# Splitting the last third of W2 on Pool in a gated cross-attention and expert block

**Profiler page.** The page is one execution under the profiler, slowest core; times in us unless marked ns, Lnnn a source line. Parts: engine busy times, 40 slices in busy tenths (PEclk is TensorE's granted clock), DMA queues, the critical chain, the costliest instruction groups (busy, mean ns, idle before and its releaser), DMA issues.

```text
span 448.6 us, 9499 instructions
## 1 busy us (share of the span) xinstructions
PE 422.0 (94%) x3565; PEld 342.4 (76%) x3565; DVE 316.8 (71%) x812; ACT 229.5 (51%) x454; POOL 190.4 (42%) x276
## 2 busy tenths in 40 slices
PE   1696999999999999999999999999999998999995
PEld 1685798865998679966999679976899668866963
DVE  4668978799848669484757669485767569495692
ACT  3556668961696046831586045930586136713620
POOL 7424205007740576043650576133750566058250
PEclk9999999999999999999999999999999999999999
DMA  8889020100130004100221003100110002000101
GB/s 279 280 289 277 9 65 2 46 2 1 51 99 6 1 1 107 47 2 1 62 55 39 1 1 107 45 5 0 45 40 7 1 1 83 1 0 1 43 1 47
DMA packets 19676, 24.19 MB, mean 54 GB/s; under 512 B 12120, under 2 KB 12344, under 8 KB 19112
## 3 DMA queue, kind: packets, MB, share of 16 engines
q1 hardware_dynamic: 19192, 17.22, 14.2%
q10 hardware_dynamic: 432, 6.30, 3.7%
HBM read 19.31 MB, written 3.67 MB: 51 GB/s over the span
## 4 chain that ended last, share of the span: by engine, by line
PE 82%; DVE 10%; ACT 4%; issue 2%; DMA 1%; POOL 1%; DVEq 0%; ACTq 0%
PE bank L1507 21%; PE bank L1509 21%; PE bank L1508 21%; PE bank L1518 4%; PE bank L1486 3%; DVE w_slots L971 2%; PE bank L1551 2%; PE bank L1537 2%; PE bank L1557 1%; PE bank L1501 1%; DVE probs L1077 1%; DVE top L1074 1%; PE bank L1495 1%; DMA x_sb<-x 1%; ACT w_slots L704 1%
## 5 line engine op out<-in xcount | busy, mean ns | idle before, releaser
L1507 PE MATMUL bank<-hT,w_slots 128*128 128x224 f16 x384 | 99.4, 259 | 0.0
L1509 PE MATMUL bank<-hT,w_slots 128*128 128x224 f16 x384 | 99.4, 259 | 0.0
L1508 PE MATMUL bank<-hT,w_slots 128*128 128x224 f16 x384 | 99.4, 259 | 0.0
L1507 PE MATMUL bank<-w_slots,act 128*112 128x512 f16 x192 | 72.9, 380 | 0.0
L1508 PE MATMUL bank<-w_slots,act 128*112 128x512 f16 x192 | 72.8, 379 | 0.0
L1509 PE MATMUL bank<-w_slots,act 128*112 128x512 f16 x192 | 72.8, 379 | 0.0
L635 POOL TENSOR_TENSOR b_sum<-b_sb,coef 112x512 f32<-112x512 f32 x15 | 15.6, 1039 | 122.2 <-DVE coef L1122 122.2
L913 ACT ACTIVATE h<-x,ln_r 112x512 f32<-112x512 f32 x16 | 13.0, 813 | 100.6 <-POOL ln_r L672 100.6
L648 POOL TENSOR_TENSOR probs<-probs,sum_rec 112x512 f32<-112x512 f32 x31 | 32.0, 1063 | 38.6 <-DVE sum_rec L1088 38.6
L641 POOL TENSOR_TENSOR b_sum<-b_sum,b_part 112x512 f32<-112x512 f32 x30 | 40.1, 1338 | 2.4
L1507 PEld LDWEIGHTS bank<-hT,w_slots 128*128 128x128 f16 x384 | 38.7, 101 | 0.3 <-issue 0.3
(11 more groups left out here) (227 smaller groups left out, 982.6 us busy)
## 6 DMA issues: line engine op xcount, KB each, us to landing
w_slots<-w ACTq DMA_DIRECT2D x2, 3072.0 KB, 11.5
x_sb<-x SPq DMA_DIRECT2D x8, 448.0 KB, 3.7
xr<-x SPq DMA_DIRECT2D x8, 448.0 KB, 5.5
out<-y SPq DMA_DIRECT2D x7, 448.0 KB, 3.3
ctx_sb<-ctx_rows SPq DMA_DIRECT2D x32, 64.0 KB, 3.7
VB<-v_sb SPq DMA_DIRECT2D x128, 4.0 KB, 1.8
w_slots<-wq SPq DMA_DIRECT2D x1, 1024.0 KB, 6.3
w_slots<-wo SPq DMA_DIRECT2D x1, 1024.0 KB, 8.8
```

Source lines behind the costliest of these rows:

```text
L1507: t.matmul(dst, left(0), right(0), start=i == 0, stop=False)
L1508: t.matmul(dst, left(0), right(1), start=False, stop=False)
L1509: last = t.matmul(dst, left(1), right(0), start=False, stop=i == len(pairs) - 1)
```

**Old kernel.**

- time, median of 3: 450.74 us (450.72 to 452.32)
- the profiled execution's own time: 450.33 us
- its span: 448.6 us
- TensorE matmul busy: 422.0 us (94%)
- VectorE busy: 316.8 us (71%)
- ScalarE busy: 229.5 us (51%)
- Pool busy: 190.4 us (42%)
- granted TensorE clock: 1.00 (the full 2.4 GHz)

**Task.**

```python
x = x + tanh(g_xattn) * attention(layernorm(x), ctx, ctx, w_q, w_k, w_v, w_out, mask)
h = layernorm(x)
gate_scores = softmax(concat(h, modality_ratio) @ gate_w + gate_b)      # (b, s, 3), the best two are kept
pre = einsum("bsd,edf->ebsf", h, w1) + b1[:, None, None, :]             # w1: 3 x 512 x 512
act = stack([tanh(pre[0]), gelu(pre[1]), silu(pre[2])])
expert_out = einsum("ebsf,efd->ebsd", act, w2) + b2[:, None, None, :]   # w2: 3 x 512 x 512
moe = sum over the two best experts, chosen by row 0 of each sequence, of top_val * expert_out
out = x + tanh(g_ffn) * moe
```

**Patch.** For chunks 28 to 31, ScalarE's rounding and VectorE's subtraction are gone. Pool scales the four chunks in place, as soon as it has written `on_root` in the second turn; then, for each chunk, it copies the scaled chunk to f16 over slot c, once VectorE's splits have read what stood there, and subtracts that top from the scaled chunk. The down products of the third expert wait for Pool's fourth subtraction.

```diff
+        LAST_PART = W2 + (NE - 1) * KC
...
                 if turn.second:
+                    pool.wait_ge(scales_ready, 4)
+                    for c in range(LAST_PART, CHUNKS):
+                        g.tensor_tensor(w_slots[:, c + AHEAD, :], w_slots[:, c + AHEAD, :],
+                                        scale_of(c).broadcast_to([P, DM]), ALU.mult).then_inc(w_scaled, 1)
+                    for c in range(LAST_PART, CHUNKS):
+                        pool.wait_ge(w_lo, c - AHEAD + 1)
+                        pool.wait_ge(w_scaled, c - LAST_PART + 1)
+                        g.tensor_copy(w_split[:, c, 0, :], w_slots[:, c + AHEAD, :]).then_inc(w_top, 1)
+                        pool.wait_ge(w_top, c - LAST_PART + 1)
+                        g.tensor_tensor(w_split[:, c, 1, :], w_slots[:, c + AHEAD, :], w_split[:, c, 0, :],
+                                        ALU.subtract).then_inc(w_rest, 1)
                     pool.wait_ge(b2_loaded, 16)
...
-                if turn.second:
-                    round_weights(W2 + 2 * KC, CHUNKS, 4)
...
-                if turn.second:
-                    split_weights(W2 + 2 * KC, CHUNKS)
...
                     if u == 0:
-                        pe.wait_ge(w_lo, W2 + (e + 1) * KC)
+                        pe.wait_ge(w_lo, W2 + min(e + 1, NE - 1) * KC)
+                        if e == NE - 1:
+                            pe.wait_ge(w_rest, KC)
```

More of the change, by code:

```diff
@@ L305, in flamingo_block @@
         w_lo = sem("w_lo")
+        w_scaled = sem("w_scaled")
+        w_top = sem("w_top")
+        w_rest = sem("w_rest")
         gate_weights = sem("gate_weights")
```

**Effect.** The edit cost 0.58% of the run time.

| | before | after |
|---|---|---|
| time, median of 12, same chip | 451.54 us (450.42 to 452.37) | 454.32 us (452.69 to 455.29) |
| ratio | | 1.0058, 95% interval 1.0044 to 1.0072 |
| span of the profiled execution | 448.6 us | 450.7 us |
| matmul / VectorE / ScalarE / Pool busy | 422.0 / 316.8 / 229.5 / 190.4 us | 423.8 / 318.9 / 227.1 / 203.5 us |

The change made the kernel 0.58% slower. The executions of both kernels lie in two groups, those of before at 450.4 to 451.1 us and at 452.0 to 452.4, those of after at 452.7 to 452.8 and at 454.3 to 455.3, so a median carries a little of how many fell in which: the medians of the two lower groups differ by 2.0 us, those of the upper groups by 2.4. The lowest times, 450.42 and 452.69, differ by 2.27 us, the spans by 2.1. VectorE lost four splits (2.73 us together) and was busy 2.1 us longer.

The account below looks back on a forecast made before the run. The matmul engine was taken to bound the second turn. A wait of about 3 us less the 0.74 us gap gave 2.2 us at full contention, taken as 1.8 us: 452.5 us predicted, range 450.2 to 454.3.

Parts of the forecast that it names:

- What bounds the place: Second turn: the matmul engine bounds the kernel; the most to win is its 0.74 us gap before the output projection.
- Pool has the time: Pool, idle for 20.04 us before 100.68, fits four scalings and eight more operations, ending near 99, before their product.
- The price on VectorE: Two activation splits took 1.27 us with Pool idle, 2.71 us with Pool working from 102.92: 0.7 us more each.
- The size of it: Pool's copies and subtractions run beside three weight splits and two activation splits: five operations at 0.7 us, 3.5 us.
- The chain of small operations before the splits: VectorE's small operations before the splits: some 0.5 to 1 us more, called a guess.
- The wait and the sum: Activation splits end near 98.6, the third down product waits about 3 us; less the 0.74 us gap, 2.2 us.
- full contention: Pool's copies and subtractions all slow VectorE: 2.2 us net; near zero if the copies do not contend; 1.8 taken.
- The way to the other side: Pool's half-precision copies leave VectorE alone, no product waits, only the gap closes: 450.0 us; no chance of its own given.
- The chances: Whole kernel: faster by over 0.5% 0.05, within 0.5% 0.57, slower by over 0.5% 0.38.

**Why the prediction was right, and where steps were off.**

The kernel became slower by 0.58% because Pool's copies and subtractions run at the same time as VectorE's operations with two SBUF sources and hold them up, until TensorE waits 2.65 us for VectorE's split of an expert's activations (from f32 into two f16 halves) in a stretch in which it does not stop when that Pool work is left out. The number that shows it is the time from Pool's last operation ahead of the changed work (`on_root`, at 80 us) to the start of the output projection in the same turn: 21.65 us before, 23.58 after. With Pool's twelve new operations left out it was 20.74 us; with them put back on buffers that nothing else touches it was 23.65, and the whole kernel went from 0.9975 to 1.0067 of the time before.

1. **What bounds the place.** That TensorE bounds the second turn and that all there is to win is its gap of 0.74 us before the output projection was right. Without the moved work anywhere, the projection starts 0.9 us sooner, 21.65 to 20.74 us. The gap is worth 0.90 us and not 0.74: it is counted from the end of a matmul, 0.38 us after its start, and in a running stream the next matmul starts after 0.22 us.
2. **Pool has the time.** The step said that an idle Pool can do the twelve operations before their results are needed. Right: it finished at 100.17 us, near the 99 that was said, and the products that need its halves came at 108.98. Pool's own end never mattered. An engine that is free is not yet an engine whose work is free.
3. **The price on VectorE.** The step said that VectorE's splits get longer beside Pool's work. It was read in the trace of before from two pairs of operations of one line and shape, 1.27 us while Pool was idle and 2.71 us while it worked (since 100.68 us, and not only from 102.92 as the step has it). The same shows after: the two activation splits took 2.52 us and not 1.27. The Trainium skill, page "SBUF — State Buffer", section "SBUF: two separate sides", says of the pair of ports that the two engines share that it is "an **exclusive lock**, not a bandwidth split", held for the whole instruction; one case of it is a VectorE operation with two SBUF inputs against a Pool operation that reads SBUF. The trace agrees: the VectorE operation on two columns that took 0.15 us before took 1.13, up to the end of Pool's 1.16 us subtraction, while the operations with a PSUM source beside Pool's scalings kept their 1.16 us.
4. **The size of it.** The step took 0.7 us for each of five operations, three weight splits and two activation splits, 3.5 us in all. That was too much: the group of four weight splits and the group of two activation splits grew by 1.25 us each, 2.50 us together. Only four operations got longer, and by 0.6 us on average: two weight splits took 1.10 and 1.64 us instead of 0.75, the activation splits 1.03 and 1.57 instead of 0.68. The engines take turns, so one weight split went ahead of the first copy that was due beside the splits, and Pool also pays (copies 0.61 to 1.07 us, subtractions 1.16 to 1.48). The chain of small operations before the splits, guessed at 0.5 to 1 us, cost 1.20 us (its end, from 90.68 to 92.03, less 0.15 us by which the turn began later). Together 3.7 us instead of 4 to 4.5.
5. **The wait and the sum.** The activation splits ended at 98.47 us (98.6 was said) and the third down product waited 2.65 us (about 3). The sum took the 0.74 us gap off and had 2.2 us for full contention; with the 0.90 us that the gap is worth it would have been nearer 2.1. The contention was full, and the projection moved by 1.93 us, the end of the trace by 2.0 (counted from the same operation). That the 1.8 us of the forecast comes so near is in part luck: 2.2 was cut to 1.8 for the chance that the copies do not contend, which they do, and 2.2 was itself too much by 0.3 us. The way to the other side, that the copies would leave VectorE alone, is not what happens: copies alone, without subtractions, stretched the weight splits from 2.74 to 3.44 us.
6. **The chances.** A time within 0.5% of the kernel before had the largest share, 0.57, and the ratio, 0.58%, came out just over it, where the share was 0.38. The sum took 1.8 us where the spans show 2.1, and 0.5% is 2.25 us. The median of 454.32 us stands 0.02 us above the end of the range, 454.3; but the kernel before took 451.54 us beside it and not 450.74, and the ratio on 450.74 gives 453.4 us, inside. The other outcome that was named, 450.0 us, lay below the range's own start of 450.2.

It is the coincidence and not the amount of work: with all twelve operations kept, but the eight later ones held back until the activation splits were done, the kernel took 0.9991 of the time before (0.9978 to 1.0004), and the splits took 2.74 and 1.28 us again. That recovers the loss, but it does not make the change a gain that can be measured: of 0.87 us won at the projection, about 0.5 us are left at the end of the trace, behind a new wait of 0.16 us for Pool in the next turn.

What stays open: the traces account for 2.0 us, and the ratio is 2.6 us of the time before. A stretch of TensorE's clock at 1.2 GHz can make up more than that: the trace without Pool's operations has a granted clock of 0.50 from 24 to 26 us, long before the changed place, and what follows comes some 1.7 us later for it (a matmul at 22.6 us stands 0.22 us behind the same one before, `on_root` 1.89 us). No run was made to show whether the change alters how often such a stretch comes, so the remaining 0.6 us is not explained here.

**What to carry to other kernels.**

Before work is given to an idle Pool, look at what VectorE does in the same microseconds: each operation of it with two SBUF sources may wait for a Pool operation to end, however small it is itself, and a chain of small operations lost as much here (1.20 us) as four weight splits of 128x512 (1.25 us). Operations from PSUM kept their length beside Pool (1.16 us for two of 128x448). If the work has to go to Pool, place it by the deadline of the VectorE results, after the last one that TensorE is about to need, and not as soon as its inputs are ready; here one added wait did that. And a gap in TensorE's stream is best measured from start to start: the 0.74 us of idle time was worth 0.90.

**What the runs showed of the hardware.**

A Pool copy from f32 to f16 with one source (0.61 us alone for 128x512) holds VectorE's two-source operations up as a subtraction does, and can become 1.07 us itself. The in-place Pool scaling of 128x512 f32 takes 1.04 us and the subtraction into f16 1.16 us. A VectorE operation of 0.15 us took 1.13 us beside the subtraction. On buffers of its own Pool costs VectorE the same: four weight splits take 3.99 us and two activation splits 2.52, as on the shared buffer, and 2.74 and 1.28 without Pool's work. A weight split of 0.75 us alone took 1.10 us beside a copy and 1.64 beside a subtraction.
